# GpSimd makes dx and its low part in slot 14, and the scatters of that slot stand two groups earlier

## The edit

In slot 14 dx and its low part were made by VectorE, behind its scans 9 and 11. Now GpSimd makes them: dx behind its C product of groups 8 and 9, the low part behind that of groups 12 and 13. The four scatters stood behind the C products that begin with groups 2, 4, 6 and 8, and now stand behind those that begin with 0, 2, 4 and 6.

```diff
             if before_last:
-                at.update(scatters=(2, 4, 6, 8))
-                at.update(scatters=(2, 4, 6, 8), dve_dx=True, sum2=1, sum3=3, relu=4, diag=5, lin=6, lin_b=7, wdt=8, z=8, abs=9, wb=9,
-                          exp=10, b=10, ln=11, wc=11, c=12, dt=8, dx=9, dx_hi=12, dx_lo=11, r_xn=2, r_logit=8, r_pexp=11,
+                at.update(scatters=(0, 2, 4, 6), dve_dx=False, sum2=1, sum3=3, relu=4, diag=5, lin=6, lin_b=7, wdt=8, z=8, abs=9, wb=9,
+                          exp=10, b=10, ln=11, wc=11, c=12, dt=8, dx=9, dx_hi=12, dx_lo=12, r_xn=2, r_logit=8, r_pexp=11,
                           r_prefix=15, r_seat_chain={n: 14 + (n - 19) / 2 for n in range(19, 22)}, r_seats=None)
```

## The computation

```python
# one layer of the scan; y is [sequence, token, channel]
dt = softplus(y @ Wdt + bdt)
Bm, Cm = y @ WB + bB, y @ WC + bC
a = exp(dt[..., None] * A)
b = (dt * y)[..., None] * Bm[:, :, None, :]     # dx = dt * y
h = linear_scan(a, b)                           # h[t] = a[t] * h[t-1] + b[t]
y = relu(einsum('bldn,bln->bld', h, Cm) + D_skip * y) @ Wlin + blin
# after two layers: decode, add, layer norm, route to 2 of 8 experts, add
```

## Baseline

| what | value |
|---|---|
| median of 3 runs | 723.42 us (721.98 to 724.17) |
| profiled execution, its own time | 723.83 us |
| its span | 722.0 us |
| VectorE busy | 596.3 us, 83% |
| TensorE busy | 537.7 us, 74% |
| GpSimd busy | 473.6 us, 66% |
| ScalarE busy | 406.2 us, 56% |
| C products on GpSimd (L469) | 128, mean 2132 ns |
| scans on VectorE (L1076) | 256, mean 1177 ns |

### Profiler output for the unedited kernel

How to read it: one execution, slowest core, us unless ns; L and a number is a source line. 1 busy time by engine, 2 the same in 40 slices (tenths; PEclk the granted TensorE clock), 3 DMA queues, 4 the chain that set the end, 5 groups by cost and what they waited for, 6 DMA issues and landing times. The chain is left out here.

```text
span 722.0 us, 12448 instructions
## 1 busy us (share of the span) xinstructions
PE 537.7 (74%) x2614; PEld 289.4 (40%) x2615; DVE 596.3 (83%) x1188; ACT 406.2 (56%) x824; POOL 473.6 (66%) x366
## 2 busy tenths in 40 slices
PE   7757576787867877679686677756669989699960
PEld 4212122233223223223232322312258888699960
DVE  3698998999999999999999998899935666266645
ACT  3545464765575567666577554552436566377730
POOL 0175756757699599788869958755824747566650
PEclk8778886987898999896799787865869999899985
DMA  7969586595684857758578485566011223222209
GB/s 173 277 168 245 139 244 151 141 213 146 160 206 111 226 139 193 171 130 219 130 187 209 102 234 124 120 178 148 16 37 52 72 62 89 71 58 60 61 29 349
DMA packets 71622, 105.41 MB, mean 146 GB/s; under 512 B 13977, under 2 KB 65022, under 8 KB 71456
## 3 DMA queue, kind: packets, MB, share of 16 engines
q1 hardware_dynamic: 61376, 91.19, 49.6%
q0 software_dynamic: 7584, 9.21, 4.6%
q10 hardware_dynamic: 2624, 4.58, 1.8%
HBM read 81.18 MB, written 16.02 MB: 135 GB/s over the span
## 5 line engine op out<-in xcount | busy, mean ns | idle before, releaser
L469 POOL TENSOR_TENSOR hc_all<-state_all,C 128x996 f32<-128x996 f32 x128 | 272.7, 2132 | 140.5 <-DVE state_all L1076 97.8
L1076 DVE TENSOR_TENSOR_SCAN state_all<-decay,psum 128x498 f32<-128x498 f32 x256 | 300.5, 1177 | 6.0 <-ACT decay L697 3.9
L697 ACT ACTIVATE decay<-spreadt,acol 128x496 f32<-128x496 f32 x256 | 178.3, 706 | 136.3 <-DMA spreadt<-steps 79.3
L1364 PE MATMUL psum<-S_dx,spreadr 128*128 128x498 f32 x256 | 162.3, 650 | 99.5 <-DVE state_all L1076 56.0
L1055 DVE TENSOR_TENSOR psum<-psum,B 128x498 f32<-128x498 f32 x256 | 168.3, 662 | 13.2 <-PE psum L1364 12.9
L1364 PEld LDWEIGHTS psum<-S_dx,spreadr 128*128 128x128 f32 x256 | 55.5, 220 | 239.5 <-DVE state_all L1076 141.6
L1262 PE MATMUL psum<-hc_all,gath 128*32 128x498 f32 x512 | 87.6, 766 | 21.3 <-POOL hc_all L469 21.1
L448 POOL DMA_INDIRECT queue<-staged,seats x64 | 82.9, 1295 | 16.3 <-issue 11.6
L1442 PE MATMUL psum<-moe_all,hT 128*128 x560 | 78.1, 284 | 2.2 <-issue 1.4
L1432 PE MATMUL psum<-hT 128*128 128x128 f32 x560 | 77.7, 284 | 2.4 <-ACT hT L673 2.0
L1442 PEld LDWEIGHTS psum<-moe_all,hT 128*128 128x128 f32 x560 | 70.5, 198 | 7.0 <-issue 6.9
(11 more groups left out here) (177 smaller groups left out, 640.0 us busy)
## 6 DMA issues: line engine op xcount, KB each, us to landing
spreadt<-steps SPq DMA_DIRECT2D x256, 249.0 KB, 4.8
xg<-queue SPq DMA_DIRECT2D x70, 65.0 KB, 1.9
steps<-dt SPq DMA_DIRECT2D x16, 249.0 KB, 2.8
S_dx<-dx_lo SPq DMA_DIRECT2D x32, 124.5 KB, 2.2
S_dx<-dx_hi SPq DMA_DIRECT2D x30, 124.5 KB, 2.3
moe_all<-w_down SPq DMA_DIRECT2D x8, 320.0 KB, 6.3
moe_all<-w_up SPq DMA_DIRECT2D x1, 2064.0 KB, 7.5
moe_all<-results SPq DMA_DIRECT2D x8, 256.0 KB, 6.6
```

What stands on the lines that cost most here:

```text
L469: nc.gpsimd.tensor_tensor(hc_all[:, (i % 8) * TOK:(i % 8 + 2) * TOK].rearrange("p (g n) -> p g n", g=2), state_all[:, i % 4:i % 4 + 2, :], ...
L697: nc.scalar.activation(decay[i % 4][:, :, 1:LENGTH], spreadt[i % AHEAD][:, :, 1:LENGTH], ACT.Exp, scale=acol[:, layer, group(i):group(i) + ...
L1076: nc.vector.tensor_tensor_scan(state[i % 4], decay[i % 4][:].rearrange("p b t -> p (b t)"), bank(DX + i % 4), 0.0, ALU.mult, ALU.add).then ...
L1364: nc.tensor.matmul(bank(DX + i % 4), spreadr[:, g % 8, :], S_dx[par][:, g // 8, :], start=True, stop=True).then_inc(rep_dx, 1)
```

## Timing with the edit

About level: a run takes 0.36% more time than it did.

The changed kernel takes 726.24 us (median of 19 runs, 723.07 to 729.07); the kernel before takes 723.72 us in 19 runs beside it. The ratio is 1.0036, 95% interval 1.0022 to 1.0049: 2.6 us slower, 1.6 to 3.5.

What follows compares the result with a forecast made beforehand. VectorE was taken to set the pace in slots 14 and 15, with slot 15's first scan delayed by the late low part, 3.2 us or perhaps 4. Sum: 723.4 + 3.4 = 726.8 us, range 724.0 to 729.0.

Steps and rivals of the forecast that it cites:

- VectorE sets the pace in slots 14 and 15: Slots 14 and 15: VectorE's operations follow almost without a gap; removing dx and its low part, about 0.66 us each, saves 1.1 us.
- the low part would follow the product of groups 12 and 13 on GpSimd: Slot 14: that product needs scan 13, ending near 481.8; product ends near 484.1, low part (1.25 us) near 485.4.
- 4.62 us from the low part's end to the first decay of slot 15: Slot 15's start: 4.62 us plus the decay's 0.71 us put the first scan at about 490.8 instead of 487.59.
- the scatters at nothing: Scatters move to gaps of GpSimd and cost nothing; the last lands earlier, helping a ScalarE copy off the path.
- one wait at the start of slot 15: Slot 15's first decay waits for step-time loads SyncE issues after the low part's copies; first scan 3.2 us later.
- The size: First scan of slot 15 3.2 us later, perhaps 4 us with slower loads; 3.4 us added to the total.
- The rival, absorption further on: Slot 15's waits and the expert stage's start absorb the delay; 1.1 us gain remains, 722.3 us; chance within 0.3%: 0.20.

## Afterwards

### Why the prediction was right

The change makes the kernel slower because it moves the end of dx's low part (`dx_lo`) in slot 14 to a place behind scan 13 and a C product of GpSimd, and the first products and the first decay of slot 15 wait for it. Measured: 726.24 us against 723.72, ratio 1.0036. In the traces the low part ends 13.65 us after the start of scan 9 of slot 14 instead of 7.01, and the first scan of slot 15 starts 19.22 us after it instead of 15.97: 3.25 us. The last scan of slot 15 stays 33.9 us behind the first one, so nothing is taken back in that slot.

Point by point:

- The prediction said that VectorE sets the pace in slots 14 and 15, so that two operations of 0.66 us off it bring 1.1 us. In the trace the last scan of slot 14 came 1.15 us sooner, counted from scan 9 of the slot.
- It said that the low part would follow the product of groups 12 and 13 on GpSimd. It did: counted from scan 9, its end was forecast at about 13.8 us and measured at 13.65.
- It added 4.62 us from the low part's end to the first decay of slot 15, then 0.71 us to the scan, and called about a microsecond more possible. Measured: 4.83 us, and 5.57 us in all instead of 5.33. The other kernels whose slot 15 waited for the low part, with the loads behind it, had 5.3 to 5.6 us.
- It put the scatters at nothing. From the first scan of slot 14 to scan 9 it took 19.40 us with the scatters early and 19.36 us before.
- It named one wait at the start of slot 15, that for the loads of step times. There are two: VectorE first waited 3.04 us for the first products' input, since TensorE needs the copy of the low part in `S_dx`, and then 1.16 us for the decay. With the first loads issued ahead of the low part the decay's wait went and the copies' wait stayed at 3.09 us; the delay fell from 3.25 to 2.05 us. The wait forecast is the one that ends last, so the sum held, but curing it alone brings about a third by the trace. This step was incomplete, and the number didn't show it.
- The size: at the start of slot 15 3.2 us was worked out, with perhaps 4, and 3.25 us measured. Into the total went 3.4 us, a value chosen between the two; measured were 2.6 us, with an interval of 1.6 to 3.5, and 3.0 in a second set of runs.
- The rival, absorption further on with a gain of 1.1 us left, did not happen. With the low part put one C product later still the kernel took 6.8 us more than before and its trace showed 6.76 us at the start of slot 15.

That the engine is not the cause is shown from both sides. With the low part on GpSimd but two groups earlier, the kernel took 723.97 us against 723.92, and the first scan of slot 15 came 1.16 us sooner than before the change. With the low part left on VectorE but put behind scan 15, and nothing else changed, it took 727.81 us against 722.96. The engine has its price: GpSimd takes 1.24 us for what VectorE does in 0.66. The Trainium skill has nearly the same relation in "GPSIMD Engine Reference", section 3.1, where an fp32 addition of two tensors with 2048 elements takes 1.96 times as long on GpSimd as on VectorE; here it is 1.9 times at 498 elements. Where the low part was early enough, this price did not show in the trace: the first scan of slot 15 came as much sooner as two operations off VectorE give.

No loss was seen of the earlier scatters: the kernel with the low part two groups earlier has them at their new place too, and no loss. They weren't tried alone. That kernel should have gained 1.16 us by its trace and its total shows no gain, with an interval of 1.7 us under to 1.4 us over, so a small gain or loss of theirs is open.

One kernel doesn't fit. With VectorE's low part behind scan 14 the trace showed a delay of 3.16 us, but the median of 12 runs was 724.00 us, equal to the kernel before (ratio 0.9985 to 1.0021). The trace is of the slowest of the 12, at 730.71 us. With the low part one scan later, the total followed the trace again. Why this one did not is not known.

### What to carry to other kernels

When an operation moves to an idle engine, ask first when its result must be there, and follow it through what waits in order behind it: here the copies, and the loads that the same queue issues after the copies. An engine that works in step with the scans, as GpSimd does here, can begin an added operation only behind the product that it stands behind; two groups in the position of one operation decided between no loss and 3 us. Look for the slack in the trace (3.6 us here, from the ready decay to its scan) and hold the new end time against it before counting the time saved on the busy engine. Do so for every path that starts at the result: here both the copies and the loads were late.

### What the runs showed of the hardware

VectorE and GpSimd got in each other's way where both read two tensors from SBUF. Three lines of the kernel before, the first from VectorE's timeline and the other two from GpSimd's:

```profile
491.39 2.07 DVE L989 TENSOR_TENSOR tab<-tab 128x8 f32<-128x8 f32 x1
```

```profile
478.21 2.40 POOL L469 TENSOR_TENSOR hc_all<-state_all,C 128x996 f32<-128x996 f32 x1 [1.32 <-DVE state_all L1076]
...
491.32 2.12 POOL L469 TENSOR_TENSOR hc_all<-state_all,C 128x996 f32<-128x996 f32 x1 [2.54 <-DVE state_all L1076]
```

A subtraction of 8 elements on each partition took 2.07 us and ended with the C product that had started 0.07 us ahead of it; the same line took 0.16 us at 595.71, where no C product ran. In the kernel with VectorE's low part behind scan 14, the low part, elsewhere 0.65 us, took 1.00 us: it started 0.46 us before the end of a C product. In the kernel before, the product at 478.21 took 2.40 us instead of 2.12, where the low part had started 0.23 us ahead of it. The Trainium skill states in "SBUF — State Buffer", section "Who interferes with whom", that a VectorE instruction with two SBUF inputs contends with a GpSimd instruction that reads SBUF, that the lock on the shared ports is exclusive, and that the order of issue decides which engine is blocked. The traces agree in both orders.

In slot 15 three small operations of the table are caught so, in the kernel before and after alike: they take 2.07, 2.12 and 2.12 us, about 1.9 us longer each than the others of their size. That is more than the change cost. Whether the kernel would gain by moving them was not tried.
